# Interference of four tokens: row tiles laid out as (token, 32 rows) on the partitions, in the last stage of a kernel

## What was changed

Rows of one tile are taken in four groups g of 32 rows. In a group a partition holds one token of one row (partition 32 n + b is token n of row 4 b + g). So one stationary per group (`share`, 128 by 128, strengths on the diagonals of 32 by 32 blocks) weighs all token pairs at once. TensorE weighs the unit vectors before they are multiplied, instead of the products after it. The sum over tokens is taken by a product with `pick`, which turns the tile at the same time, and the squared norm by products with a column of ones. `u` and the stationaries are double; the loops are written out; the order of the head's parts between the tiles is new. The gathered strengths are moved into the new layout in the first stage, by 17 transfers through `s_rows`.

```diff
+            pool.wait_ge(gathered, 16 * RT * N)
+            pool.dma_start(t["s_rows"].rearrange("r p a -> p r a"), rows[:, :, :]).then_inc(strength_moved, 16)
+            pool.wait_ge(strength_moved, 16)
+            for i in range(N):
+                for g in range(4):
+                    pool.dma_start(t["strength"][32 * i:32 * i + 32, :, N * g:N * g + N],
+                                   t["s_rows"].rearrange("r (b g) a -> g b r a", g=4)[g, :, :, N * i:N * i + N])\
+                        .then_inc(strength_moved, 16)
...
-        t["RI"] = chip.scratch("RI_scratch", (RT, P, N, 2, 512))
+        t["RI"] = chip.scratch("RI_scratch", (RT, N, P, 2, 512))
...
-        u = sb("u", [P, N, 2, 512])
-        pair = sb("pair", [P, 12, 512])
-        diag = sb("diag", [P, 2, len(OFF), P])
+        u = sb("u", [P, 2, G, 2, 512])
+        pick = sb("pick", [P, LANES])
+        share = sb("share", [P, 2, G * N, LANES])
...
         # TensorE
-            def weights_zero(r, par, is_first):
...
-                for j in range(N):
...
-                    others = [i for i in range(N) if i != j]
-                    for i in others:
-                        mm = weigh(par, i, j, zero[:, i, :], i == others[0], False)
...
+            def shares(r):
+                pe.wait_ge(share_ready, r + 1)
+                for k in range(6):
+                    half, c = k // 3, k % 3
+                    item = share_item(r, k)
...
+                    item_free(item)
+                    for n in range(2):
+                        g = 2 * half + n
+                        x = u[:, r % 2, g, c, :] if c < 2 else zero[:, g, :]
+                        mm = pe.matmul(bank[:, 2 * (item % 2) + n, :],
+                                       share[:, r % 2, N * g:N * g + N, :].rearrange("p j b -> p (j b)"), x,
+                                       start=True, stop=True)
+                    mm.then_inc(item_done, 1)
+
+            def turn_sup(r):
...
+                for half in range(2):
+                    pe.wait_ge(weighed, 2 * r + half + 1)
+                    for c in range(2):
+                        for g in (2 * half, 2 * half + 1):
+                            for d in range(DT):
+                                mm = pe.matmul(bank[:, 4 + c, d * P + g:(d + 1) * P:G],
+                                               ri[:, r % 2, g, c, d * P:(d + 1) * P], pick[:, :], start=True, stop=True)
...
+            for p in range(PAIRS):
+                r, q = 2 * p, p - 1
+                if p >= 1:
+                    measure(q, 0)
+                    measure(q, 1)
+                if p >= 2:
+                    top2(q - 1)
+                shares(r)
+                if p >= 1:
+                    sum_squares(r - 1)
+                if p >= 2:
+                    top3(q - 1)
+                if p >= 1:
+                    measure(q, 2)
+                turn_sup(r)
+                if p >= 1:
+                    measure(q, 3)
+                    post(q)
+                shares(r + 1)
+                sum_squares(r)
+                if p >= 1:
+                    turn_z(q)
+                turn_sup(r + 1)
+                if p >= 1:
+                    top1(q)
...
         # VectorE
-                dve.tensor_scalar(norm2, norm2, 1e-37, None, ALU.max).then_inc(norm2_ready, 1)
...
-            def cosines(r):
...
-            def shares(r, par):
...
-            def superpose(r, par):
...
+            def weigh(r, half):
+                g = slice(2 * half, 2 * half + 2)
+                item = share_item(r, 3 * half)
+                u_r, u_i = u[:, r % 2, g, 0, :], u[:, r % 2, g, 1, :]
+                for k, x in ((0, u_r), (1, u_i)):
+                    dve.wait_ge(item_done, item + k + 1)
+                    dve.tensor_tensor(x, bank[:, slot(item + k), :], x, ALU.mult).then_inc(item_used, 1)
+                dve.wait_ge(item_used, item + 2)
+                dve.tensor_tensor(u_r, u_r, u_i, ALU.add).then_inc(parts_added, 1)
...
+                dve.tensor_tensor(u_r, bank[:, slot(item + 2), :], u_r, ALU.add).then_inc(item_used, 1)
...
+                dve.tensor_tensor(ri[:, r % 2, g, :, :], ri[:, r % 2, g, :, :],
+                                  u[:, r % 2, g, 0:1, :].broadcast_to((P, 2, 2, 512)), ALU.mult).then_inc(weighed, 1)
...
+            for p in range(PAIRS):
+                r, q = 2 * p, p - 1
+                if p >= 1:
+                    split_sup(r - 1)
+                if p >= 2:
+                    low(h_hi, h_lo, q - 1)
+                newton(r)
+                unit(r, 0)
+                unit(r, 1)
+                add_squares(r + 1)
...
+                if p >= 1:
+                    amp(q, 0)
+                weigh(r, 0)
+                if p >= 1:
+                    amp_low(q, 0)
+                weigh(r, 1)
...
```

More of the change, by code:

```diff
@@ L83, in encoder_first_layer @@
         ids = sb("ids_sb", [P, RT, N], I32)
+        rows = sb("strength_rows", [P, RT, N * N])
         x_loaded = [chip.sem(f"a_x_loaded{i}") for i in range(2)]
@@ L148, in _ @@
                     pool.indirect_dma_start(
-                        out=t["strength"][:, r, i * N:(i + 1) * N], out_offset=None,
+                        out=rows[:, r, i * N:(i + 1) * N], out_offset=None,
                         in_=t["tables"][i],
@@ L1119, in store @@
                     pool.wait_ge(r_done, 4 * u + r + 5)
-                    pool.dma_start(t["RI"][4 * half + r, :, n], ri[:, r, :, :]).then_inc(ri_stored[r], 16)
+                    pool.dma_start(t["RI"][4 * half + r, n], ri[:, r, :, :]).then_inc(ri_stored[r], 16)
             with pool.Fori(0, N - 1) as n:
@@ L1314, in interference_and_top @@
 def interference_and_top(nc, chip, t, out):
-    PAIRS = ((0, 1), (0, 2), (0, 3), (1, 2), (1, 3), (2, 3))
-    OFF = [(i, j) for i in range(N) for j in range(N) if i != j]
+    G = 4
+    LANES = P // G
     W = 2 * P
+    PAIRS = RT // 2
     with ExitStack() as mem:
@@ L1344, in interference_and_top @@
         pieces.append((t["wt2"], [x[:, :, :] for x in w2]))
-        ri = sb("ri_in", [P, 2, N, 2, 512])
-        u = sb("u", [P, N, 2, 512])
-        norm2, inv = u[:, :, 0, :], u[:, :, 1, :]
-        pair = sb("pair", [P, 12, 512])
-        zero = sb("zero", [P, N, 512])
-        sup = [ri[:, par, 0, :, :] for par in range(2)]
-        sumsq = sb("sumsq", [P, 2])
+        ri = sb("ri_in", [P, 2, G, 2, 512])
+        u = sb("u", [P, 2, G, 2, 512])
+        inv2 = sb("inv2", [P, G, 512])
+        zero = sb("zero", [P, G, 512])
+        pick = sb("pick", [P, LANES])
+        share = sb("share", [P, 2, G * N, LANES])
+        ones = sb("ones", [P, 1])
+        tiny = sb("tiny", [P, 1])
+        sup_sq = sb("sup_sq", [P, 2, 512])
         inorm = sb("inorm", [P, 2])
-        strength = sb("strength_now", [P, 2, N * N])
-        diag = sb("diag", [P, 2, len(OFF), P])
         sup_t = [parts(f"sup_t{c}", [P, DT, W]) for c in ("r", "i", "n")]
@@ L1422, in flat, with norm2, inv, share_item @@
             return x.rearrange("p a b -> p (a b)")
+        def norm2(r):
+            return u[:, r % 2, :, 0, :]
+        def inv(r):
+            return u[:, r % 2, :, 1, :]
+        def share_item(r, k):
+            return 6 * r + max(r - 1, 0) + k
+        def sum_item(r):
+            return 6 * min(r + 2, RT) + r
+        def slot(item):
+            return slice(2 * (item % 2), 2 * (item % 2) + 2)
         block = mem.enter_context(nc.Block())
@@ L1444, in _ @@
                 split.load(sp, j)
+            load(2)
+            load(3)
             sp.wait_ge(t["ri_last_stored"], 16 * 4)
-            with sp.Fori(1, RT // 2) as p:
-                load(2 * p, 0, False)
-                load(2 * p + 1, 1, False)
+            for r in range(4, RT):
+                load(r)
         @block.gpsimd
         def _(pool):
+            pool.memset(ones[:, :], 1.0).then_inc(consts_made, 1)
+            pool.memset(tiny[:, :], 1e-37).then_inc(consts_made, 1)
             pool.wait_ge(t["y_last_stored"], 16 * RT)
-            with pool.Fori(0, RT // 2) as q:
+            for q in range(PAIRS):
                 pool.wait_ge(z_turned, 2 * (q + 1))
-                pool.dma_start(rows_x[:, :, :], t["y"][8, bass.ds(2 * q, 2)].rearrange("r p f -> p r f"))\
+                pool.dma_start(rows_x[:, :, :], t["y"][8, 2 * q:2 * q + 2].rearrange("r p f -> p r f"))\
                     .then_inc(hx_loaded, 16)
-                pool.wait_ge(y_copied, q + 1)
-                pool.dma_start(out[bass.ds(W * q, W), :].rearrange("b c -> c b"), y_row).then_inc(stored, 16)
-            pool.wait_ge(stored, 16 * (RT // 2))
+                if q >= 1:
+                    pool.wait_ge(y_copied, q)
+                    pool.dma_start(out[W * (q - 1):W * q, :].rearrange("b c -> c b"), y_row[:, :]).then_inc(stored, 16)
+            pool.wait_ge(y_copied, PAIRS)
+            pool.dma_start(out[W * (PAIRS - 1):W * PAIRS, :].rearrange("b c -> c b"), y_row[:, :]).then_inc(stored, 16)
```

(325 more changed lines are left out.)

204 lines of the change are left out of this document (49 added, 155 removed).

## What the kernel has to compute

```python
phase = arctan2(Ii*Rj - Ri*Ij, Ri*Rj + Ii*Ij)     # [b, i, j, d]
f     = cos(phase) * strength[..., None]          # strength[b, i, j] is gathered from tables
sup_r = einsum('bijd,bjd->bd', f, R)
sup_i = einsum('bijd,bjd->bd', f, I)
norm  = sqrt(sum(sup_r**2 + sup_i**2, -1, keepdims=True) + 1e-8)
sup_r, sup_i = sup_r / norm, sup_i / norm
mr  = sup_r @ meas_Mr.T - sup_i @ meas_Mi.T
mi  = sup_r @ meas_Mi.T + sup_i @ meas_Mr.T
amp = sqrt(mr**2 + mi**2)
z   = gelu(layernorm(amp @ post_W.T + post_b))
h   = relu(concat([z, r_x]) @ W_top1 + b_top1)
y   = relu(h @ W_top2 + b_top2) @ W_top3
```

## Baseline

| | |
|---|---|
| median of three runs | 3245.49 us (3242.41 to 3246.16) |
| the profiled execution | 3246.0 us, span 3244.4 us |
| TensorE busy over the span | 3052.1 us, 94% |
| VectorE busy over the span | 1471.5 us, 45% |
| ScalarE busy over the span | 994.0 us, 31% |
| first load of `ri_in` in the last stage | at 2764.03 us |
| mean granted TensorE clock | 0.97 |

### Its profile

One profiled execution on the slowest core, in us unless ns is written; L12 is line 12 of the kernel. 1 busy time (PEld: TensorE's weight loads), 2 busy tenths in 40 slices (PEclk: granted clock), 3 DMA queues, 4 the chain that ended last, 5 costly groups with the idle time before them and its releaser, 6 DMA issues. The chain is left out here.

```text
span 3244.4 us, 42334 instructions
## 1 busy us (share of the span) xinstructions
PE 3052.1 (94%) x16400; PEld 2562.9 (79%) x16400; DVE 1471.5 (45%) x2390; ACT 994.0 (31%) x1606; POOL 210.0 (6%) x275
## 2 busy tenths in 40 slices
PE   9999999998999999999799999998799999588886
PEld 7888888886888888888799999998688888256565
DVE  3222222222521144122566677666434342788871
ACT  3111111112621145112333433333313231444432
POOL 4000000000101121111000000000000000000000
PEclk9999999999999999999899999999799999789997
DMA  5222222232634355235422222222443422311100
GB/s 173 79 78 78 77 75 77 78 103 66 194 101 101 100 162 156 74 88 144 156 104 103 92 83 84 103 103 97 141 145 128 156 90 91 122 51 58 58 6 7
DMA packets 138970, 323.12 MB, mean 100 GB/s; under 512 B 22784, under 2 KB 55568, under 8 KB 132752
## 3 DMA queue, kind: packets, MB, share of 16 engines
q1 hardware_dynamic: 114032, 240.23, 22.1%
q0 software_dynamic: 24864, 81.89, 8.6%
HBM read 219.31 MB, written 102.76 MB: 99 GB/s over the span
## 5 line engine op out<-in xcount | busy, mean ns | idle before, releaser
L41 PE MATMUL psum<-w_hi,x_hi 128*128 128x512 f32 x1152 | 449.3, 390 | 7.7 <-DVE w_lo L205 7.7
L43 PE MATMUL psum<-w_hi,x_lo 128*128 128x512 f32 x1152 | 449.1, 390 | 0.0
L42 PE MATMUL psum<-w_lo,x_hi 128*128 128x512 f32 x1152 | 449.1, 390 | 0.0
L41 PE MATMUL psum<-h_hi,w_hi 128*128 128x512 f32 x1024 | 399.8, 390 | 3.6 <-DVE s_lo L502 3.2
L43 PE MATMUL psum<-h_hi,w_lo 128*128 128x512 f32 x1024 | 398.6, 389 | 0.0
L42 PE MATMUL psum<-h_lo,w_hi 128*128 128x512 f32 x1024 | 398.4, 389 | 0.0
L205 DVE TENSOR_TENSOR w_lo<-w_raw,w_hi 128x512 fp32r<-128x512 f32 x144 | 99.0, 692 | 560.2 <-ACT w_hi L171 560.0
L475 DVE TENSOR_TENSOR w_lo<-w_raw,w_hi 128x512 fp32r<-128x512 f32 x176 | 121.5, 691 | 440.7 <-ACT w_hi L417 439.9
L171 ACT ACTIVATE w_hi<-w_raw 128x512 fp32r<-128x512 f32 x144 | 90.8, 631 | 603.8 <-PE psum L43 603.7
L41 PEld LDWEIGHTS psum<-w_hi,x_hi 128*128 128x128 f32 x1152 | 217.0, 188 | 52.8 <-DVE x_lo L220 7.7
L417 ACT ACTIVATE w_hi<-w_raw 128x512 fp32r<-128x512 f32 x176 | 110.8, 630 | 465.0 <-PE psum L43 456.1
(11 more groups left out here) (239 smaller groups left out, 6058.5 us busy)
## 6 DMA issues: line engine op xcount, KB each, us to landing
w_raw<-in_w SPq DMA_DIRECT2D x320, 256.0 KB, 2.7
y_scratch<-y_rows POOLq DMA_DIRECT2D x64, 256.0 KB, 2.3
z<-y_scratch POOLq DMA_DIRECT2D x16, 1024.0 KB, 6.3
oT_scratch<-o_hi SPq DMA_DIRECT2D x16, 1024.0 KB, 4.0
oT_scratch<-o_lo SPq DMA_DIRECT2D x16, 1024.0 KB, 5.9
oT_hi<-oT_scratch SPq DMA_DIRECT2D x16, 1024.0 KB, 10.3
oT_lo<-oT_scratch SPq DMA_DIRECT2D x16, 1024.0 KB, 11.7
ri_in<-RI_scratch SPq DMA_DIRECT2D x8, 2048.0 KB, 8.1
```

The costliest lines, as they stand in the source:

```text
L41: pe.matmul(out, a_hi, b_hi, start=start, stop=False)
L42: pe.matmul(out, a_hi, b_lo, start=False, stop=False)
L43: return pe.matmul(out, a_lo, b_hi, start=False, stop=stop)
```

## Timing with the edit

Slower: a run takes 1.5% more time than it did.

| | before | after |
|---|---|---|
| median | 3245.81 us (4 runs) | 3291.75 us (4 runs, 3287.88 to 3301.25) |
| ratio | | 1.0148, 95% interval 1.0131 to 1.0165 |
| span of the profiled execution | 3244.4 us | 3299.6 us |
| mean granted TensorE clock | 0.97 | 0.947 |

The change made the kernel 1.5% slower; 53 us less had been forecast. The earlier stages take as long as before: the first load of the last stage starts at 2765.49 us, 1.5 us later. So the loss lies in the last stage. A trace is of one execution, here the slowest of the four and 9.5 us above the median, so a difference between rows of two kernels can be off by 10 to 15 us.

The account below looks back on a forecast made before the run. The prediction took the chain of waits between VectorE and TensorE in the last stage, the final 480 us or so, as the bound. Savings of 45 + 20 - 12 = 53 us gave 3192 us, range 3164 to 3222.

Parts of the forecast that it names:

- TensorE sheds at least 6 us per tile: Last stage: 36 of 48 products go, 8 us for turning and adding tokens and 2 for the norm come; 12 per pair.
- VectorE sheds about 7 us per tile: Last stage, per tile: 22.3 us of operations go, 14.4 and 0.7 us are added; net about 14 us less per pair.
- A pair shrinks from 99 to 84 us, three times: Last stage, pairs of row tiles with the head of the previous pair: 15 us saved in each of three.
- The first pair of tiles, ahead of those three, gains 20 us: Last stage, first pair, taken to be VectorE's chain alone: 20 us saved.
- The drain, from the last turn to the end, grows by 12 us: End of the span, 77 us before: some 12 us more, as the previous pair's top work precedes the last measurement.
- The other side: Slower case, last stage: TensorE idles in small pieces, its clock falls, 114 us come back, near 3306 us; chance of slower 0.08.

## Review

### Why the prediction was wrong

The main cause of the measured outcome is the turn of each tile by 32 narrow products of 32 columns. With the old eight transposes put back in their place (the sum over the tokens then left out), and all else as changed, the kernel took 3239.9 us instead of 3291.8 us. That is 52 us less, and the change had cost 46. The products cost in two ways. Each is two instructions, and each of these has a weight load of its own; with 128 columns instead of 32 an instruction still took 0.112 us at the full clock: 7.2 us per tile for 64, where eight transposes took 0.9 us. And while the narrow products ran, TensorE's granted clock was mostly at its lower level (0.50 to 0.70 on the mean of each turn) although the engine was never idle, so that the turn took 10 to 13 us and the head's products behind it took 0.21 us instead of 0.12. Widening the products to 128 columns, with no fewer of them, gave 37 us back (3255.1 us; part of the sum over the groups was left out), with the clock at 1.00 during six of seven turns.

The turn explains the loss, but not the whole miss of 100 us. Even with the old transposes the kernel stood 48 us above the 3192 us forecast: two of its three pairs then took 99.0 and 94.5 us, where 84 us had been counted on, and the time ahead of the pairs shrank by 10 us instead of 20. Of the cause of that part the runs show only that a change of order on ScalarE took 11 us off; how the rest divides between waits and the lower clock (0.83 in a pair, 0.97 before) stays open.

Step by step:

- *TensorE sheds at least 6 us per tile.* This is the step that failed first. The forecast counted 48 products before and 12 after. The 48 are instructions, and the 12 remaining products are 24 of them, 10.6 us rather than 5.3 at the full clock; with that alone put right, the 6 us shrink to 0.6. For the turn it added 8 us; the turn took 11.6 us on the mean (93.1 over eight tiles) where the transposes had taken 1.15, so it added 10.5. The norm's products were set at 2 us and took 2.4. In the whole stage weighing, turn and norm took 106.3, 93.1 and 18.9 us, 218.3 together, where weighing and transposes had taken 177.6 and 9.2. With the head at the lower clock TensorE's busy time rose by 45.8 us instead of falling by 48.
- *VectorE sheds about 7 us per tile.* Right: 62.5 us in eight tiles, 7.8 each. It bought nothing: in a pair of 116 us VectorE was busy for 67.5 us.
- *A pair shrinks from 99 to 84 us, three times.* The three took about 103, 116 and 118 us. This failed a second time without the narrow turn: 85.4, 99.0 and 94.5 us. The one that came out as forecast is the one without top layers, which in the new order come a loop step later. Where they stand in the pair, TensorE was busy for 80 and VectorE for 67 of the 99 us, so what was taken off the two engines did not come off the chain of waits between them. Moving the amplitude ahead of the copies on ScalarE took 11 us off the kernel with the old turn, with no work removed. Which waits make up the rest was not tried.
- *The first pair of tiles, ahead of those three, gains 20 us.* It gained nothing: the stage's start to the copies of its second tile took 110 us both times. The trace shows 3.9 and 5.5 us of waits for weights brought in by DMA on its chain, and a turn of 12.4 us. With the old turn put back it took 99.3 us to the end of that turn, 10 us less than before the change.
- *The drain, from the last turn to the end, grows by 12 us.* Right: 12.8 us, from 75.0 to 87.8 (the 77 us named in the forecast run from the start of the last turn, not from its end).
- *The other side: the engines alternate through a two-slot ring of PSUM banks, the clock falls, 3306 us.* The clock fell, from 0.97 to 0.79 in a pair, and the time came within 15 us of that. But the chance given to it was 0.08, and the cause was another in part, so the nearness of the number is luck: 0.79 rose to 0.89 when only the narrow products were widened. With the old turn, in a pair with TensorE idle for 19 us, it was 0.83, so waits account for a part.

### What to carry to other kernels

Before replacing wide products by narrow ones, count instructions in the trace, not products in the source, and price each by what an instruction with a weight load of its own takes there; a sum across partitions that needs 32 stationaries per tile can cost more than the arithmetic it saves elsewhere. Look at the granted clock inside the stretch of the narrow work and just behind it, for a busy engine is not thereby a fast one. When work is taken off two engines, check that the chain between them gets shorter too.

### What the runs showed of the hardware

A product in full float32 stands in the trace as two instructions, each with its weight load. In a turn of 64 instructions of 32 columns the granted clock went from 1.00 to 0.50 with TensorE busy all the time; with 128 columns, written without the stride, it stood at 1.00 in six of seven turns, and the wider work took less time (7.15 us instead of 9.8 to 13.5). Products of a single column point the same way: without 14 of 16 such instructions per tile, the untouched turns took 78.5 instead of 93.1 us.
